# Edges, node rows and score rows of a two-layer graph kernel asked for at other moments

**Profile.** The page is one execution under the profiler, slowest core; times in us unless marked ns, Lnnn a source line. Parts: engine busy times, 40 slices in busy tenths (PEclk is TensorE's granted clock), DMA queues, the critical chain, the costliest instruction groups (busy, mean ns, idle before and its releaser), DMA issues. The chain is left out here.

```text
span 3296.6 us, 101505 instructions
## 1 busy us (share of the span) xinstructions
PE 3064.1 (93%) x40072; PEld 2795.8 (85%) x40072; DVE 3045.2 (92%) x4914; ACT 2749.8 (83%) x6951; POOL 155.1 (5%) x251
## 2 busy tenths in 40 slices
PE   5777699999999999699999999988999999999995
PEld 4666577777778777699999999988999999999993
DVE  8999889999999997799999999988999999999996
ACT  6988788888888885799999999976888888888886
POOL 0000000000000000000000000000111111111110
PEclk9988899999999997799999999998999999999998
DMA  2000022222222222233333333325554555555541
GB/s 66 13 13 12 10 103 93 92 86 92 93 91 93 92 87 47 65 97 97 97 97 97 96 97 96 97 58 162 161 163 160 163 163 161 162 164 163 160 141 41
DMA packets 173135, 333.06 MB, mean 101 GB/s; under 512 B 54860, under 2 KB 108704, under 8 KB 172576
## 3 DMA queue, kind: packets, MB, share of 16 engines
q1 hardware_dynamic: 170996, 323.30, 32.2%
q10 hardware_dynamic: 1660, 3.20, 0.4%
HBM read 320.77 MB, written 5.66 MB: 99 GB/s over the span
## 5 line engine op out<-in xcount | busy, mean ns | idle before, releaser
L987 PE MATMUL l_gathered<-xp,l_src_onehot 128*128 128x128 bf16 x7203 | 467.0, 221 | 11.2 <-DVE l_src_onehot L900 11.2
L1398 PE MATMUL l_gathered<-hp,l_onehot 128*128 128x128 bf16 x7203 | 458.9, 219 | 0.0
L682 PE MATMUL sc_z<-sc_onehot,pq 128*128 128x256 f32 (+1 forms) x2450 | 429.4, 298 | 27.6 <-DVE sc_leaky L595 18.3
L987 PEld LDWEIGHTS l_gathered<-xp,l_src_onehot 128*128 128x128 bf16 x7203 | 407.9, 99 | 26.4 <-DVE l_src_onehot L900 11.7
L766 ACT ACTIVATE sc_leaky<-sc_z 128x1024 f32<-128x1024 f32 (+3 forms) x325 | 309.4, 952 | 142.4 <-PE sc_z L686 139.5
L595 DVE SCALAR_TENSOR_TENSOR sc_leaky<-sc_z,sc_leaky 128x1024 f32<-128x1024 f32 (+3 forms) x325 | 370.1, 1139 | 59.9 <-ACT sc_leaky L766 52.3
L825 DVE TENSOR_TENSOR l_lane<-iota_b,l_lane_pairs 128x896 bf16<-128x896 bf16 x686 | 420.7, 613 | 0.0
L1398 PEld LDWEIGHTS l_gathered<-hp,l_onehot 128*128 128x128 bf16 x7203 | 406.6, 98 | 0.4
L686 PE MATMUL sc_z<-sc_onehot,pq 128*128 128x256 f32 (+1 forms) x2450 | 401.0, 286 | 0.0
L1412 PE MATMUL l_acc<-e,l_lane_wide 128*128 128x132 f32 x2744 | 385.3, 283 | 0.7 <-ACT e L1476 0.6
L682 PEld LDWEIGHTS sc_z<-sc_onehot,pq 128*128 128x128 f32 x2450 | 344.6, 196 | 40.2 <-issue 38.8
(11 more groups left out here) (242 smaller groups left out, 6114.5 us busy)
## 6 DMA issues: line engine op xcount, KB each, us to landing
rows_got<-edge_rows_wide SPq DMA_DIRECT2D x343, 448.0 KB, 3.7
l_got<-edge_rows_src SPq DMA_DIRECT2D x343, 224.0 KB, 3.2
placed<-edge_rows SPq DMA_DIRECT2D x144, 512.0 KB, 3.7
out_dram<-X SPq DMA_DIRECT2D x12, 256.0 KB
edge_rows<-bin_bytes SPq DMA_DIRECT2D x98, 6.1 KB
edge_rows_wide<-bin_rows SPq DMA_DIRECT2D x98, 12.2 KB
sc_last_rows<-edge_rows SPq DMA_DIRECT2D x24, 64.0 KB, 3.5
placed<-edge_rows SPq DMA_DIRECT2D x6, 256.0 KB, 4.0
```

The lines of the kernel that those rows point to most:

```text
L682: nc.tensor.matmul(z[:, b, 0:nw, :], PQ[:, b0 + b, q, 0:C], hot[:, r % HOTS, b, 0, 0:nw, :], start=(b == u and q == 0), stop=False)
L987: ins = nc.tensor.matmul(gps[:, t % 2, i * P:(i + 1) * P], hot[:, t % RING, i, :], parts[:, g * GX + i, q, :], start=(q == 0), stop=(q == 2))
L1398: ins = nc.tensor.matmul(gps[:, t % 2, i * P:(i + 1) * P], dst_hot[:, t % RING, i, :], hp[:, g * GX + i, q, 0:C], start=(q == 0), stop=(q ...
```

**Starting point.**

- median of 3 executions: 3279.44 us (3279.33 to 3297.03)
- profiled execution, its own time: 3298.39 us
- its span in the trace: 3296.6 us
- TensorE matmul busy: 3064.1 us (93%)
- VectorE busy: 3045.2 us (92%)
- ScalarE busy: 2749.8 us (83%)
- mean granted clock of TensorE: 0.965
- moved by DMA: 333.06 MB, mean 101 GB/s

**Task.**

```python
# layer 0
hi, hj = x[src], x[dst]
e = leaky_relu(concat([hi, hj]) @ w, 0.2) @ a            # one score per edge
att = exp(e) / segment_sum(exp(e), src)[src]
x = layernorm(x + segment_sum(hi * att, dst))
# layer 1, four heads of 32 channels
H = x @ W
s = exp(leaky_relu(H_s[src] + H_t[dst], 0.2) - max)
agg = scatter_add(src, s / (denom[src] + EPS) * H[dst]) + x @ residual_projection
x = layernorm(x + elu(agg))
```

**Modification.** The edges of window 0 signal a semaphore of their own (`zero_read`), and their keys are placed alone; those of window 1 are placed after the first `find`. The node rows are loaded in two transfers: blocks 0 to 6 in the first stage, the rest by ScalarE's queue at the start of binning. The loads of the first two groups of score rows are issued in binning, ahead of the stores of the last window, after the stores of the 48 windows before it have landed. The wait for the last stores moves from the end of binning to the third pair from the end in the score stage. The byte and row buffers move into space of `e0`.

```diff
 bin_windows, SyncE
                 for n in range(NB):
+                    if n == NB - 1:
+                        sp.wait_ge(s["key_spread"], NB)
+                        sp.wait_ge(s["spread"], NB)
+                        sp.wait_ge(s["same"], NB)
+                        for h in range(2):
+                            sp.wait_ge(stored[h], 80 * (NB // 2))
+                        for j in range(2):
+                            load_score_rows(sp, k, rows, 0, j, 8, score_rows(k)[:, j], k.score_rows[j])
                     sp.wait_ge(s["bytes"], n + 1)
...
-                for h in range(2):
-                    sp.wait_ge(stored[h], 80 * ((NB + 1 - h) // 2))
 bin_windows, VectorE
-                place_keys(0, slice(0, FIRST), k.first_read, FIRST, k.first_edges)
+                place_keys(0, slice(0, 1), k.zero_read, 1, k.first_edges)
                 for n in range(-2, NB + 1):
                     if n + 2 < NB:
                         find(n + 2)
+                    if n == -2:
+                        place_keys(0, slice(1, FIRST), k.first_read, FIRST - 1, k.first_edges)
 bin_windows, TensorE
                     if n == 0:
+                        pe.wait_ge(k.x_first, 16)
+                    if n == CHUNK:
                         pe.wait_ge(k.x_loaded, 32)
 bin_windows, ScalarE
+                full = x.shape[0] // P
+                act.dma_start(X[:, CHUNK:full, :], x[CHUNK * P:full * P].rearrange("(b p) c -> p b c", p=P)).then_inc(k.x_loaded, 16)
                 spread_key(0)
                 spread_key(1)
 score_edges, SyncE
                 for pair in range(PAIRS):
-                    for j in range(6):
+                    if pair == PAIRS - 3:
+                        for h in range(2):
+                            sp.wait_ge(k.stored[h], 80 * ((NB + 1 - h) // 2))
+                    for j in range(2 if pair == 0 else 0, 6):
 load_and_place, SyncE and ScalarE
-                    sp.dma_start(k.first_edges[:, a, 0, :], arr[0:WIN].rearrange("(p t) -> p t", p=P)).then_inc(k.first_read, 16)
+                    sp.dma_start(k.first_edges[:, a, 0, :], arr[0:WIN].rearrange("(p t) -> p t", p=P)).then_inc(k.zero_read, 16)
...
-                act.dma_start(X[:, 0:NFULL, :], x[0:NFULL * P].rearrange("(b p) c -> p b c", p=P)).then_inc(k.x_loaded, 16)
+                act.dma_start(X[:, 0:CHUNK, :], x[0:CHUNK * P].rearrange("(b p) c -> p b c", p=P)).then_inc(k.x_first, 16)
```

More of the change, by code:

```diff
@@ L106, in load_windows, with score_rows, load_score_rows, bin_windows @@
                          arr[bass.ds(o, WIN)].rearrange("(p a t) -> p a t", p=P, a=1)).then_inc(arrives, 16)
-def bin_windows(nc, k, PQ, rows, wide_rows, src_rows, X, src, dst):
+def score_rows(k):
+    return k.spare_bytes[:, 0:2 * 8 * R_BYTES].rearrange("p (g c) -> p g c", g=2)
+def load_score_rows(sp, k, rows, pair, j, w, to, arrives):
+    of_rows = rows[pair, 16 * j:16 * j + 2 * w]
+    if pair == PAIRS - 1:
+        to = to.rearrange("p (a n l) -> p a n l", n=2, l=P)[:, :, 0, :]
+        sp.dma_start(to, of_rows[:, 0, :].partition_broadcast(P)).then_inc(arrives, 16)
+    else:
+        sp.dma_start(to, of_rows.rearrange("a n l -> (a n l)").partition_broadcast(P)).then_inc(arrives, 16)
+def bin_windows(nc, k, PQ, rows, wide_rows, src_rows, X, x, src, dst, e0):
     NB, RING, E = NBK, 3, dst.shape[0]
@@ L126, in bin_windows @@
             "x_in_sbuf", "const", "product", "high", "rest", "low")}
-        stored = [ctx.semaphore(f"bin_stored{h}") for h in range(2)]
+        stored = k.stored
         read = [ctx.semaphore(f"bin_read{h}") for h in range(2)]
@@ L144, in bin_windows @@
         raw = sb("raw", [P, 2, 2 * NB], BF16)
-        as_bytes, as_rows = sb("bytes", [P, 2, P], mybir.dt.uint8), sb("rows", [P, 2, P], BF16)
+        late = e0[:].rearrange("p a b -> p (a b)")[:, 2304:2496]
+        as_bytes = late[:, 0:64].bitcast(mybir.dt.uint8).rearrange("p (h l) -> p h l", h=2)
+        as_rows = late[:, 64:192].bitcast(BF16).rearrange("p (h l) -> p h l", h=2)
         xt = sb("x_turned", [P, 2, C])
@@ L173, in _ @@
                         c = n // CHUNK + 2
-                        sp.wait_ge(s["keyed"], c + 1)
+                        sp.wait_ge(s["keyed"], c + 2)
                         load_windows(sp, k, src, dst, edges[:, c % 2], c * CHUNK, slice(0, CHUNK), read[c % 2])
-                for h in range(2):
-                    sp.wait_ge(stored[h], 80 * ((NB + 1 - h) // 2))
             @block.vector
@@ L364, in spread_key @@
                 def spread_key(n):
-                    if n in (0, FIRST, SECOND):
-                        act.wait_ge(s["keyed"], 1 + (0, FIRST, SECOND).index(n))
+                    if n in (0, 1, FIRST, SECOND):
+                        act.wait_ge(s["keyed"], 1 + (0, 1, FIRST, SECOND).index(n))
                     elif n % CHUNK == 0:
-                        act.wait_ge(s["keyed"], n // CHUNK + 3)
+                        act.wait_ge(s["keyed"], n // CHUNK + 4)
                     if n >= SPREADS:
@@ L485, in score_edges @@
             "closed", "counted", "count_summed", "flagged")}
-        loaded = [ctx.semaphore(f"sc_loaded{h}") for h in range(2)]
+        loaded = k.score_rows
         last_loaded = ctx.semaphore("sc_last_loaded")
         last_got = sb("last_rows", [P, R_BYTES], mybir.dt.uint8)
-        got = k.spare_bytes[:, 0:2 * 8 * R_BYTES].rearrange("p (g c) -> p g c", g=2)
+        got = score_rows(k)
         away = k.spare_away.rearrange("p (a n l) -> p a n l", n=2, l=P)
@@ L571, in _ @@
                             sp.wait_ge(s["away"], late_steps(used + 1))
-                        load(pair, j, 8, got[:, j % 2], loaded[j % 2])
+                        load_score_rows(sp, k, rows, pair, j, 8, got[:, j % 2], loaded[j % 2])
                     if pair >= 1:
                         sp.wait_ge(s["hot"], last_group_step(pair - 1, 6) + 1)
-                    load(pair, 6, 1, last_got[:], last_loaded)
+                    load_score_rows(sp, k, rows, pair, 6, 1, last_got[:], last_loaded)
             @block.vector
@@ L2408, in gnn_program @@
         k.w0_ext, k.w0 = w0x[:], w0x[:, :, 0:C]
-        k.x_loaded, k.first_read = ctx.semaphore("x_loaded"), ctx.semaphore("first_read")
+        k.x_loaded, k.x_first = ctx.semaphore("x_loaded"), ctx.semaphore("x_first")
+        k.zero_read, k.first_read = ctx.semaphore("zero_read"), ctx.semaphore("first_read")
+        k.stored = [ctx.semaphore(f"rows_stored{h}") for h in range(2)]
+        k.score_rows = [ctx.semaphore(f"score_rows{h}") for h in range(2)]
         k.rows_loaded = [ctx.semaphore(f"rows_loaded{h}") for h in range(LOADS_1)]
@@ L2431, in gnn_program @@
             PQ = scope.enter_context(nc.sbuf_tensor("pq", [P, NBK, 2, 2 * C], mybir.dt.float32r))
-            bin_windows(nc, k, PQ, rows, wide_rows, src_rows, X, src, dst)
+            k.spare_bytes = placed[:].rearrange("p a b c -> p (a b c)").bitcast(mybir.dt.uint8)
+            bin_windows(nc, k, PQ, rows, wide_rows, src_rows, X, x, src, dst, e0)
             k.spare_away = placed[:].rearrange("p a b c -> p (a b c)")[:, 4096:4096 + 512]
             k.spare_parts = placed[:].rearrange("p a b c -> p (a b c)")[:, 4608:4608 + 12 * NBK]
-            k.spare_bytes = placed[:].rearrange("p a b c -> p (a b c)").bitcast(mybir.dt.uint8)
             score_edges(nc, k, PQ, rows, e0, den, flag, E)
```

**Estimate beforehand.** The prediction took two gaps where all engines await a transfer, whichever engine bounds the steady work: 4.4 us at the step to scores and 1 us at the start, together 5.4 us less, gave 3274 us, range 3268 to 3281 us.

**After the run.** Run time stayed within half a per cent, down by 0.3%.

| | before | after |
|---|---|---|
| median | 3279.44 us (15 executions, 3277.06 to 3300.57) | 3272.13 us (15 executions, 3270.13 to 3274.04) |
| ratio of the executions | | 0.997, 95% interval 0.9958 to 0.9982 |
| profiled execution, its own time | 3298.39 us | 3272.64 us |
| its span | 3296.6 us | 3270.8 us |
| mean granted clock of TensorE | 0.965 | 0.974 |

The change takes 7.3 us off the median, 0.2%. So the two spans differ by 25.8 us, of which only some 7 us can be the change's.

The account below looks back on a forecast made before the run.

Parts of the forecast that it names:

- The step to scores: From binning to scores: 3.3 us less as score rows are already there, 1.1 us less without awaiting the stores' landing; 4.4 us.
- The start: Start of binning: VectorE begins at about 14.7 us, not 20.37, but most of the 5.65 us wait comes back one step later.
- The term of 1 us: Start of binning: 1 us kept, as windows 2 and 3 are placed at about 26.3 us instead of 27.26.
- The rivals: Start of binning: node rows delay windows 2 and 3 to 35 us or later, 3283 us; slower by over 1%: chance 0.01.
- forecast shift: After both gaps: steady work is unchanged, so what is saved there moves all that follows forward; together 5.4 us.

**Why the prediction came out as it did.**

The forecast was 5.4 us less, 3274 us in a range of 3268 to 3281 us, as 4.4 us at the step from binning to scores and 1 us at the start of binning. Measured were 7.3 us less, 3272.13 us.

The main cause of the 7.3 us is the removal of waits for transfers at both ends of binning. The step to the score stage went from 6.35 to 2.05 us from the last store to the first one-hot; done alone it brought 3.8 us (3275.69 us against 3279.53). The start of binning brought the second sum of ranks on VectorE, that of window 1, from 37.35 to 35.15 us; done alone it took 2.9 us off (3276.63 us against 3279.53). The interval of that ratio, 0.9973 to 1.0008, holds 1, so this half rests on the rows: with the new start or a part of it the second sum stood at 34.66 to 35.34 us in five traces, with the old start at 37.35 to 38.46 in three. Between the changed kernel and a second trace of the kernel before, the first one-hot of the scores moved by 7.0 us (405.70 for 412.70).

**The step to scores was right.** It was forecast as 3.3 us for score rows that are already there and 1.1 us for the landing of the stores, 4.4 us in all. The trace shows 3.4 and 0.9 us, 4.3 in all; with the landing of the last stores awaited again and the score rows still asked for ahead, the step took 3.19 us, which puts 1.1 us on the landing. The Trainium skill, page "DMA: Bandwidth & Descriptors", section "Anatomy of one DMA — SWDGE (gpsimd) path", puts most of the fixed cost of about 2 us, for a transfer that GpSimd issues, into confirming that the last byte has landed. The stores here are issued by SyncE, and no run splits their landing further; the 1.1 us are what of it lay open.

**The start was mis-sized, though its chain was right as far as it went.** It was forecast that VectorE begins to place keys at 14.7 us (it was 14.66), that the rest of the node rows holds back the edges of windows 2 and 3, and that these are placed at 26.3 us (25.84), with 1 us kept of a wait of 5.65. The term of 1 us is the one that failed: 2.2 us were kept in the trace, and 2.9 us of the median with the start alone. 0.5 us of the error is the arrival of the edges, half of which is that 2.75 MB were reckoned for the rest of the node rows, and 41 blocks of 65,536 bytes are 2.69 MB. The rest is a wait that the sum did not have. Right behind the placing of windows 2 and 3, VectorE had waited 1.55 us for TensorE's rank matmuls; in the changed kernel they begin 3.1 us sooner (24.68 for 27.78), run while VectorE waits for the edges and places them, and only a wait of 0.71 us for ScalarE is left there. The sum ended at the transfer, where the next wait in the same engine's order would have been the place to end it.

**The rivals.** That the rest of the node rows holds the edges of windows 2 and 3 back until 35 us, for 3283 us in all, did not happen: they landed at about 25.8 us, before the traffic of the node rows faded (261 GB/s from 24 to 26 us, 93 from 26 to 28). That SyncE's edges wait behind rows that ScalarE's queue loads is shown by two kernels that differ in the loads of the node rows alone, both with windows 0 and 1 awaited together: with all node rows ahead the edges of window 1 were there at 21.14 us, with seven blocks ahead at 14.80 us. The Trainium skill, page "DMA: Bandwidth & Descriptors", section "Queues, rings and completion order", says that the engines alternate between queues, but that a semaphore's increment lands only after every earlier write of that DMA engine, across its queues. The trace of the kernel before is in keeping with the second half, as a small transfer asked for at 13.11 us was not seen before 20.37 us; whether its bytes were there sooner, or came late as the engines were full, no run here shows.

**Two parts of the change remove the same wait.** With the node rows in one load and window 0 on a semaphore of its own, the second rank sum was at 35.34 us; with two loads and windows 0 and 1 awaited together it was at 34.81 us; with both at 35.15, and with neither, the new step kept, at 38.46. Their effects don't add.

**What the forecast shift met on its way.** It was assumed that steady work passes a shift on. The score stage took 836.8 to 837.9 us in all eight traces, so it does. Binning between its second rank sum and its last store took 370.98 and 368.89 us in two traces of the kernel before, so it adds an uncertainty of 2 us of its own, which is as large as the gain of the start. That is why one pair of traces, in which the last store moved by 4.68 us, would have put too much on the start.

**What to carry to other kernels.**

When a wait is taken away ahead of a pipelined loop, follow the same engine to its next wait and the one behind it: what is left there, of other engines too, decides what is kept, and a transfer put off for the sake of an early start comes back as a wait one step later. At a stage's edge, ask for the next stage's first rows before the last stores, and await those stores only before they are read. Both waits lay open on all engines here, so that 4.3 us less in the rows came out as 3.8 us less in the median. Take the size of a gain of this kind from marks inside the trace, and trace the old kernel twice before blaming a change for a difference between two spans.

**What the hardware showed.**

- TensorE's granted clock fell to half (1.2 of 2.4 GHz) near the end of the score stage in every trace of this study; in some executions it fell 20 us or more sooner, with matmuls still to do. The kernel before was traced twice. In its second trace the clock fell between 1295 and 1305 us, when TensorE was busy 3.88 and then 2.28 of 5 us. In the first it fell between 1270 and 1275 us, though TensorE had been busy 20.00 us from 1240 to 1260 and 9.95 of the next 10 us, and it was 0.50 in all of the next 40 us. The early fall costs 17 to 20 us by the traces: from the last full load of score rows to the end it was 2044.1 and 2046.9 us in the two traces that have it and 2026.2 to 2028.6 us in the six others. Executions longer by about 20 us came 2 in 15, 4 in 29 and 5 in 19 times with the kernel before, and in none of 15 with the kernel after, but in 3 of 10 with the last stores awaited again, and in 1 of 12 and 1 of 11 with the new start alone and without window 0's semaphore; so the change doesn't rule it out. What sets it off is open.
- The same at a small scale takes part in binning's length. A window takes 7.27 us as a rule, by VectorE, but the 36 matmuls that fill its slots take 1.79 us at full clock (1.00) and 3.10 us at half (0.50), and where the slower ones fall ahead of VectorE's next step, it waits longer. VectorE's waits for these matmuls from 38 to 401 us sum to 5.7 us in the trace in which binning took 370.98 us and to 3.0 us in the one in which it took 367.56. The first two rows are of the kernel before, the other two of the kernel after, window 47's fill and VectorE's step behind it:

```profile
394.78 3.10 PE L317 MATMUL bin_slots<-bin_payload,bin_lanes 128*128 128x98 bf16 x36 [1.69 <-DVE bin_payload L245]
...
397.91 2.03 DVE L238 TENSOR_TENSOR bin_lanes<-iota_b,bin_rank 128x3584 bf16<-128x3584 bf16 x1 [3.06 <-PE bin_slots L317]
```

```profile
391.72 1.79 PE L340 MATMUL bin_slots<-bin_payload,bin_lanes 128*128 128x98 bf16 x36 [1.80 <-DVE bin_payload L266]
...
393.55 2.02 DVE L259 TENSOR_TENSOR bin_lanes<-iota_b,bin_rank 128x3584 bf16<-128x3584 bf16 x1 [1.75 <-PE bin_slots L340]
```

The Trainium skill, page "TensorE: Matmul & The Clock Gate", section "Part 1: The HAM clock gate", has two levels of that clock, a half and a full one. The stretches show both, 0.50 and 1.00, and values between them where both occur in one stretch: from 1270 to 1275 us the first trace of the kernel before has 0.68, and four equal matmuls of L682 took 0.56 us at 1271.38 and 1.09 us at 1274.64.
